# Score banks of one head and four banks for maxima in a streamed attention

## The edit

The scores of each head get a bank of their own out of three that are used in turn, and each head has its own exponential of 512 columns. The bank that this frees goes to the ring of the maxima, which has four. The order of the products on TensorE, and the places of the maxima among them, stay as they were.

```diff
-        ps_s = [ctx.enter_context(nc.psum_tensor(f"{name}_ps_s{i}", [P, 2, QC], F32)) for i in range(2)]
-        plan.set_ring([ctx.enter_context(nc.psum_tensor(f"{name}_ps_m{i}", [P, QC], F32)) for i in range(3)])
+        ps_s = [ctx.enter_context(nc.psum_tensor(f"{name}_ps_s{i}", [P, QC], F32)) for i in range(3)]
+        plan.set_ring([ctx.enter_context(nc.psum_tensor(f"{name}_ps_m{i}", [P, QC], F32)) for i in range(4)])
...
-            def scores(p, u):
+            def scores(p, h):
 
                 s, i, kt = plan.pairs[p]
-                if p >= 1:
-                    pe.wait_ge(s_prob, 2 * (p - 1) + u + 1)
-                for hh in range(2):
-                    h = 2 * u + hh
-                    for k in range(0, P, COLUMNS):
-                        mm = pe.matmul(ps_s[u][k:k + COLUMNS, hh, :],
-                                       maxima.key(s, h, ROW_MAX + 1, kt * P + k, COLUMNS),
-                                       maxima.query(s, h, ROW_MAX + 1, 0, QC), start=True, stop=True)
-                    if hh == 0:
-                        maxima_products(plan.places[p][u])
+                n = GH * p + h
+                if n >= len(ps_s):
+                    pe.wait_ge(s_prob, n - len(ps_s) + 1)
+                for k in range(0, P, COLUMNS):
+                    mm = pe.matmul(ps_s[n % len(ps_s)][k:k + COLUMNS, :],
+                                   maxima.key(s, h, ROW_MAX + 1, kt * P + k, COLUMNS),
+                                   maxima.query(s, h, ROW_MAX + 1, 0, QC), start=True, stop=True)
                 mm.then_inc(s_scores, 1)
...
-                pe.wait_ge(s_prob, 2 * (p + 1))
+                pe.wait_ge(s_prob, GH * (p + 1))
...
                     scores(p, 0)
+                    maxima_products(plan.places[p][0])
                     scores(p, 1)
+                    scores(p, 2)
+                    maxima_products(plan.places[p][1])
+                    scores(p, 3)
                     maxima_products(plan.places[p][2])
...
-                for u in range(2):
-                    act.wait_ge(s_scores, 2 * p + u + 1)
-                    if p >= 2 and u == 0:
+                for h in range(GH):
+                    n = GH * p + h
+                    act.wait_ge(s_scores, n + 1)
+                    if p >= 2 and h == 0:
                         act.wait_ge(s_pv, p - 1)
-                    act.activation(prob[:, p % 2, 2 * u:2 * u + 2, :], ps_s[u][:, :, :], ACT.Exp,
+                    act.activation(prob[:, p % 2, h, :], ps_s[n % len(ps_s)][:, :], ACT.Exp,
                                    scale=scale).then_inc(s_prob, 1)
```

## What the kernel has to compute

```python
attn = jax.nn.softmax(jnp.einsum('bhqd,bhkd->bhqk', q, k) * SCALE, axis=-1)
out = jnp.einsum('bhqk,bhkd->bhqd', attn, v)
return jnp.einsum('bnd,ed->bne', out, fc_w) + fc_b + x
```

```python
scores = jnp.einsum('bhqd,bhkd->bhqk', qh, kh)
attn = jax.nn.softmax(scores, axis=-1)
ctx = jnp.einsum('bhqk,bhkd->bhqd', attn, vh)
```

## Baseline

| | us |
|---|---|
| median of three runs (range) | 3154.45 (3149.6 to 3155.65) |
| the profiled execution, its own time | 3158.21 |
| its span | 3156.4 |
| the streamed attentions, from 1300 to 2690 us | 1390 |
| busy in it: TensorE | 1348.51 |
| VectorE | 1213.90 |
| ScalarE | 975.60 |
| one exponential, 1024 columns | 1.021 |

### Its profile

The page is one execution under the profiler, slowest core; times in us unless marked ns, Lnnn a source line. Parts: engine busy times, 40 slices in busy tenths (PEclk is TensorE's granted clock), DMA queues, the critical chain, the costliest instruction groups (busy, mean ns, idle before and its releaser), DMA issues. The chain is left out here.

```text
span 3156.4 us, 85067 instructions
## 1 busy us (share of the span) xinstructions
PE 2783.8 (88%) x35706; PEld 1409.0 (45%) x35707; DVE 2059.6 (65%) x4240; ACT 1566.9 (50%) x2122; POOL 267.7 (8%) x381
## 2 busy tenths in 40 slices
PE   6796978999986988799999999999999999379992
PEld 3574643444443553244344443433333333246661
DVE  4444138888843236688899898989999995412224
ACT  2232213666662222266777776766676778023331
POOL 2113011000010001300000000000000000210003
PEclk9897988999997998699999999999999999589996
DMA  5412032011001004221211221111111110711112
GB/s 157 120 44 94 0 106 79 20 22 39 3 2 37 1 12 131 74 61 45 57 43 41 62 52 37 45 45 55 45 44 45 45 45 2 260 45 32 32 33 88
DMA packets 114940, 173.56 MB, mean 55 GB/s; under 512 B 19946, under 2 KB 90491, under 8 KB 114211
## 3 DMA queue, kind: packets, MB, share of 16 engines
q1 hardware_dynamic: 108772, 160.02, 17.7%
q0 software_dynamic: 5824, 8.49, 0.9%
HBM read 127.63 MB, written 40.51 MB: 53 GB/s over the span
## 5 line engine op out<-in xcount | busy, mean ns | idle before, releaser
L1307 DVE TENSOR_REDUCE d_part_max<-d_ps_m 128x1 f32<-128x512 f32 (+1 forms) x1964 | 1126.9, 630 | 91.0 <-PE d_ps_m L1294 56.7
L1622 ACT ACTIVATE d_prob<-d_ps_s 128x1024 f32<-128x1024 f32 x928 | 898.6, 1021 | 342.8 <-PE d_ps_s L1484 336.3
L1294 PE MATMUL d_ps_m<-k_st,q_st 97*32 97x512 bf16 (+1 forms) x5296 | 480.9, 361 | 22.2 <-DVE d_part_max L1307 18.0
L1484 PE MATMUL d_ps_s<-q_st,k_st 98*32 98x512 bf16 x5104 | 441.1, 382 | 9.7 <-ACT d_prob L1622 8.3
L698 DVE TENSOR_REDUCE x_part_max<-x_att_ps_m 128x1 f32<-128x512 f32 (+2 forms) x578 | 307.6, 585 | 43.4 <-PE x_att_ps_m L683 17.3
L939 ACT ACTIVATE x_att_prob<-x_att_ps_s 128x1024 f32<-128x1024 f32 (+3 forms) x296 | 258.2, 921 | 131.1 <-PE x_att_ps_s L820 78.1
L1294 PEld LDWEIGHTS d_ps_m<-k_st,q_st 97*32 97x32 bf16 x5296 | 143.5, 96 | 279.5 <-DVE d_part_max L1307 130.5
L1502 PE MATMUL d_ps_o<-d_prob,a_values 128*32 128x512 f32 x2048 | 267.1, 595 | 0.0
L1294 PE MATMUL d_ps_m<-q_st 97*32 97x512 bf16 (+1 forms) x2560 | 231.9, 362 | 2.6 <-DVE d_part_max L1307 0.6
L1484 PEld LDWEIGHTS d_ps_s<-q_st,k_st 98*32 98x32 bf16 x5104 | 138.8, 97 | 187.7 <-issue 74.7
L1502 PE MATMUL d_ps_o<-d_prob,x_values 128*32 128x512 f32 x1664 | 215.4, 593 | 0.4 <-ACT d_prob L1622 0.4
(11 more groups left out here) (328 smaller groups left out, 3336.2 us busy)
## 6 DMA issues: line engine op xcount, KB each, us to landing
k_st<-parts_k SPq DMA_DIRECT2D x90, 256.0 KB, 5.6
k_st<-parts_k SPq DMA_DIRECT2D x90, 208.0 KB, 4.7
l_w<-in_l_w SPq DMA_DIRECT2D x16, 1024.0 KB, 13.4
q_st<-parts_q SPq DMA_DIRECT2D x48, 256.0 KB, 5.0
q_st<-parts_q SPq DMA_DIRECT2D x192, 64.0 KB
q_st<-parts_k SPq DMA_DIRECT2D x30, 256.0 KB
q_st<-parts_k SPq DMA_DIRECT2D x30, 208.0 KB
parts_q<-a_proj_parts SPq DMA_DIRECT2D x16, 384.0 KB, 2.5
```

Source lines behind the costliest of these rows:

```text
L1294: mm = pe.matmul(bank[q:q + COLUMNS, 0:w], self.query(s, h, ROW_MASK + 1, a * P + q, COLUMNS), self.key(s, h, ROW_MASK + 1, k, w), start=T ...
L1307: dve.tensor_reduce(self.part[:, h * QT + a, i:i + 1], bank[:, 0:w], AX.X, ALU.max).then_inc(s_read, 1)
L1484: mm = pe.matmul(ps_s[u][k:k + COLUMNS, hh, :], maxima.key(s, h, ROW_MAX + 1, kt * P + k, COLUMNS), maxima.query(s, h, ROW_MAX + 1, 0, QC) ...
L1622: act.activation(prob[:, p % 2, 2 * u:2 * u + 2, :], ps_s[u][:, :, :], ACT.Exp, scale=scale).then_inc(s_prob, 1)
```

## Expected

TensorE and VectorE were taken as nearly level, each waiting for the other in turn. About 52 us won and 28 us lost gave near -24 us: 3130 us predicted, range 3085 to 3190.

## Measured

The edit hardly moved the run time (-0.32%).

With the change the kernel takes 3143.71 us (median of nine runs, 3139.36 to 3147.57), before it 3155.65 us in the same comparison (nine runs, 3149.6 to 3162.93). The ratio is 0.9968, 95% interval 0.9958 to 0.9977: faster by 0.3%, some 10 to 12 us. 24 us had been forecast, and the time lies inside the range.

The account below looks back on a forecast made before the run.

Parts of the forecast that it names:

- What bounds the stretch: In the some 1390 us where the change acts, TensorE and VectorE nearly level per key tile, 2.60 against 2.73 us.
- The gain: Fourth maxima bank lets TensorE run one product further ahead: 45 to 60 us won of 185 us waits, mostly second attention.
- The loss: Fourth head's scores wait for the first head's bank: 0.06 to 0.1 us a tile, 28 to 46 us over 464 tiles.
- still stands ahead: In each key tile, once the first head's bank is free at about 1.1 us, the fourth head's load must still follow.
- The strongest way to the other side: ScalarE's copies and table loads also delay the first exponential: 0.2 us every tile, 93 us against 50 won, about 3195 us.
- ScalarE's own cost: ScalarE's exponentials per key tile grow from 2.04 to at most 2.4 us, still under the tile's 2.60.

## Afterwards

### Why the direction was right and the size was not

**The main cause.** The kernel gains 0.3% because a fourth bank in the ring lets TensorE run past late reductions: added to three score banks and cut exponentials, it alone takes the streamed attentions from 1402.2 to 1373.9 us, 28.4 us. Most of that is given back by the bank taken from the scores: with the same exponentials and three ring banks, three score banks in place of four take 24.7 us more. Cutting the exponentials of 1024 columns in two, with four single score banks, wins 5.4 us by itself. -5.4 + 24.7 - 28.4 gives the -9.1 us of the profiled stretch.

**What bounds the stretch: half right.** TensorE and VectorE were called level, each waiting for the other. With three ring banks late reductions did cost time: with half the columns left out of each long one in the kernel before (423 ns in place of 682), an undisturbed step of the cross attention fell from 36.65 to 34.68 us. In the kernel after the same shortening moved that step by 0.01 us, so TensorE, busy 35.28 of its 35.35 us, and the score banks set its pace.

**The gain: mis-sized, and this step failed.** 45 to 60 us were taken from 185 us of waits of weight loads for VectorE. The fourth bank, added to three score banks, took these waits from 154.6 to 64.7 us, 90 us less, and the time fell by 28.4. The sum of the loads' waits is no time lost: in the undisturbed tile a load for scores waits 0.32 us, put down to ScalarE, while the matmuls ahead of it stream, and its own start at the usual distance. Even those shortened reductions, in the kernel before, took only 35.8 us off the attentions, less than was forecast for one bank. That most of the gain would come in the cross attention was right: 19.4 of the 28.4 us lie there. In the self attention an undisturbed step gained only 0.3 us by the shortened reductions, from 42.75 to 42.44.

**The loss: near in size by luck, wrong in place.** 28 us were forecast from a loop in every key tile, 0.06 to 0.1 us each, because the fourth head's scores wait for the first head's exponential. The tile grew from 2.60 to 2.62 us. The step that failed is the load that "still stands ahead": once released, the load is followed by its matmul after 0.01 us. With the fourth head's scores moved some 0.22 us later, an undisturbed tile takes 0.02 to 0.035 us less and the kernel 10 us less. The 24.7 us that three score banks cost in place of four lie mainly elsewhere, 15.8 in the seven steps that close a chunk. There two table loads and a square root hold ScalarE 2.9 us, and TensorE, in one such step, idles 2.20 us with three heads in flight; it idled 1.42 us before, with two pairs of heads, and 0.67 us with four single score banks. With the change the granted clock falls behind this idle in four of the seven closings, before in one. With the square root left out the closings take 22.5 us less. Another 4.0 us lie in the last two steps, where the three banks stretch a tile of the last from 1.96 to 2.18 us, with ScalarE and TensorE each waiting for the other.

**The strongest way to the other side** had ScalarE's table loads delay the first exponential on every tile, to about 3195 us. Table loads did cost time, but in the seven closings and not on 464 tiles.

**ScalarE's own cost** was put at up to 2.4 us a tile; four exponentials in a row take 2.06 us, two of the double width 1.94.

### What to carry to other kernels

A PSUM bank moved from one ring to another is a trade: price both rings by the time of a step, with the consumer's work halved on one side and one bank fewer on the other, not by the sum of waits in the trace. Here a fourth score bank was worth most where ScalarE is held up (15.8 of 24.7 us in seven steps around table loads), a fourth bank for maxima most where VectorE is nearly full (19.4 of 28.4 us in the cross attention, where it is busy 34.0 of the 35.35 us of a step). A wait of a weight load counts only where the matmuls ahead of it have ended.

### What the runs showed of the hardware that was not expected

An idle of 2.20 us in TensorE behind the square root, amid a busy stretch, was followed by a granted clock of 0.57 over 4 us, in which a product with the values took 1.93 us in place of 1.03. It is not certain, and between 1.33 and 2.21 us the length of the idle made no difference that shows. In all the profiles of this case, 28 closings have an idle of 1.84 to 2.21 us, and 12 of them the dip; ten have one of 1.33 to 1.43 us, and four of them the dip; eleven have one of 0.90 us or less, and none. What decides within the first two groups stays open. With the change, closings with such a dip took about 1.5 us longer than those without (54.23 against 52.75 us, 46.0 against 44.35).

Instructions of ScalarE overlap when they follow each other: four of 603 ns take 2.06 us, not 2.41, so cutting a double-width exponential costs 0.06 us. The Trainium skill, "ScalarE: Activation LUTs", section "What ACT_TABLE_LOAD costs", says that neighbours overlap by about 93 ns; these rows give (4 x 603 - 2060) / 3 = 117 ns, and here they decide.
